# Layer 3's keys, values and query-weight blocks made among the expert tiles of layer 2

**Profile.** One profiled execution on the slowest core, in us unless ns is written; L12 is line 12 of the kernel. 1 busy time (PEld: TensorE's weight loads), 2 busy tenths in 40 slices (PEclk: granted clock), 3 DMA queues, 4 the chain that ended last, 5 costly groups with the idle time before them and its releaser, 6 DMA issues. The chain is left out here.

```text
span 993.8 us, 14420 instructions
## 1 busy us (share of the span) xinstructions
PE 749.6 (75%) x4788; PEld 524.2 (53%) x4788; DVE 594.6 (60%) x1362; ACT 385.0 (39%) x790; POOL 328.1 (33%) x368
## 2 busy tenths in 40 slices
PE   6896789882696755796869858999677738885894
PEld 4575434542685633785459713233256637663784
DVE  5784645625456785539657856777166564965442
ACT  3332345554343311244443405766411123342373
POOL 0354220100751413654006523001017730330674
PEclk9998688995897975797879967999979978995797
DMA  9504151015554100110000151310221122101113
GB/s 402 204 1 123 37 156 42 10 39 217 162 176 147 70 0 22 40 53 10 1 1 1 38 122 67 86 26 2 106 69 53 51 59 108 63 1 43 41 52 96
DMA packets 47302, 74.41 MB, mean 75 GB/s; under 512 B 5552, under 2 KB 37616, under 8 KB 46736
## 3 DMA queue, kind: packets, MB, share of 16 engines
q1 hardware_dynamic: 42304, 63.40, 19.8%
q0 software_dynamic: 4928, 10.10, 3.3%
HBM read 57.75 MB, written 21.63 MB: 80 GB/s over the span
## 5 line engine op out<-in xcount | busy, mean ns | idle before, releaser
L1555 DVE TENSOR_REDUCE arena<-psum 128x2 f32<-128x1024 f32 (+3 forms) x128 | 127.1, 1021 | 77.1 <-PE psum L2341 47.4
L1063 ACT ACTIVATE arena<-psum 128x512 f32<-128x512 f32 (+3 forms) x256 | 115.9, 516 | 82.8 <-PE psum L2354 45.4
L820 POOL TENSOR_TENSOR arena<-arena,small 128x616 f32<-128x616 f32 x56 | 67.9, 1215 | 146.4 <-DVE small L1484 146.1
L856 POOL DMA_INDIRECT arena<-tokens_in,row_i x77 | 76.7, 996 | 97.2 <-DVE row_i L1862 54.7
L2338 PE MATMUL psum<-arena 72*128 72x512 bf16 (+3 forms) x256 | 82.7, 394 | 25.2 <-DMA arena<-parts_q 12.3
L2257 PE MATMUL psum<-values_out_all,arena 128*128 128x128 f32 x560 | 77.7, 287 | 27.8 <-ACT arena L1027 27.8
L2257 PEld LDWEIGHTS psum<-values_out_all,arena 128*128 128x128 f32 x560 | 68.4, 195 | 37.6 <-ACT arena L1027 36.4
L861 POOL DMA_INDIRECT sorted_out<-arena,row_i x77 | 76.2, 989 | 36.4 <-issue 16.5
L1014 ACT ACTIVATE arena<-arena 128x616 f32<-128x616 f32 x56 | 40.2, 717 | 108.2 <-DVE arena L1480 108.2
L2598 PE MATMUL psum<-arena,wexp 128*128 128x128 f32 x488 | 71.3, 292 | 13.8 <-DVE arena L1935 4.9
L2351 PE MATMUL psum<-arena 75*128 75x512 bf16 (+3 forms) x256 | 75.8, 361 | 4.8 <-DMA arena<-arena 3.1
(11 more groups left out here) (350 smaller groups left out, 1455.6 us busy)
## 6 DMA issues: line engine op xcount, KB each, us to landing
arena<-experts SPq DMA_DIRECT2D x24, 514.0 KB, 6.1
parts_k<-wexp SPq DMA_DIRECT2D x12, 384.0 KB, 2.8
arena<-parts_k SPq DMA_DIRECT2D x48, 96.0 KB
arena<-parts_q SPq DMA_DIRECT2D x48, 96.0 KB
wexp<-experts SPq DMA_DIRECT2D x8, 514.0 KB, 4.8
arena<-rows SPq DMA_DIRECT2D x8, 512.0 KB, 8.5
arena<-sorted_out SPq DMA_DIRECT2D x14, 256.0 KB, 3.4
tokens_in<-values_out_all SPq DMA_DIRECT2D x6, 512.0 KB, 5.1
```

Source lines behind the costliest of these rows:

```text
L820: pool.tensor_tensor(e, e, inv, ALU.mult).then_inc(e_mul, 1)
L856: pool.indirect_dma_start(r["xin"][:, j % 8 * P:(j % 8 + 1) * P], None, tokens_in[l], bass.IndirectOffsetOnAxis(ap=row_i[:, j:j + 1], axis ...
L1063: act.activation(p_self[:, n % 2, kt % 2, j, lo:S], bank(t_bank("keys", c, k), lo, S), ACT.Exp, scale=DS ** -0.5).then_inc(ut_ok, 1)
L1555: dve.tensor_reduce(top[:, x % 2, qt, j:j + 2], src, AX_X, ALU.max, negate=True).then_inc(us_ok, 1)
```

**Timings so far.**

- timed, median: 998.53 us
- profiled execution, its own time: 995.85 us
- span of the profile: 993.8 us
- TensorE (PE) busy: 749.6 us, 75%
- VectorE (DVE) busy: 594.6 us, 60%
- ScalarE (ACT) busy: 385.0 us, 39%
- GpSimd (POOL) busy: 328.1 us, 33%
- mean granted TensorE clock: 0.857

**Task.**

```python
# layer 2, mixture of experts: two of eight experts for each token, and a shared one
shared = swiglu(h2, sh_gate, sh_up, sh_down)
gate = jnp.einsum('td,edf->etf', h2, e_gate)
up = jnp.einsum('td,edf->etf', h2, e_up)
eout = jnp.einsum('etf,efd->etd', jax.nn.silu(gate) * up, e_down)
spec = jnp.einsum('etd,te->td', eout, combine)
x = x + (X + shared + spec)      # cut: residuals of the block and of the layer

# layer 3, cross-attention: 16 heads of 64
q = jnp.einsum('bnd,ed->bne', layernorm(x), Wq)
k = jnp.einsum('bmd,ed->bme', context, Wk)
v = jnp.einsum('bmd,ed->bme', context, Wv)
sim = jnp.einsum('bhid,bhjd->bhij', q, k) * scale
out = jnp.einsum('bhij,bhjd->bhid', jax.nn.softmax(sim, axis=-1), v)
x = x + out @ Wo.T + bo
```

**Patch.** Of `prep(3)`, the keys, the values and the "a" products move into the tile loop of layer 2. After the output of tiles 5 to 10 TensorE makes three groups of keys and three of values, after tiles 12, 14, 16 and 18 one "a" product each. They use banks 6 and 7, which are free once VectorE has added the shared expert's output; a new semaphore tells TensorE of that. ScalarE copies each of them out after the SiLU of the next tile, the values too, which VectorE split before. What is left of `prep(3)` after the tiles is "w" and "vw". The hunk with the semaphore's name is left out here.

```diff
@@ -438,6 +438,16 @@
 
         def pair_banks():
             return [(0, 0, 3), (1, 3, 6), (2, 6, 8)]
+
+        def early3(j):
+
+            steps = {5: ("k", 0), 6: ("k", 1), 7: ("k", 2), 8: ("v", 0), 9: ("v", 1), 10: ("v", 2),
+                     12: ("a", 0), 14: ("a", 1), 16: ("a", 2), 18: ("a", 3)}
+            return steps.get(j, (None, 0))
+
+        def early_bank(kind, i):
+
+            return 6 + (i + (kind == "v")) % 2
 
         def own_blocks(dst, l, first, last, which):
 
@@ -926,9 +936,9 @@
 
             def prep(l):
                 keys, values, out_rows = prepared(l)
-                if l in (1, 3):
+                if l == 1:
                     act.wait_ge(k_ps, KEYS_PS[l] + 1)
-                    for n, first, last in pair_banks()[0:2 if l == 1 else 3]:
+                    for n, first, last in pair_banks()[0:2]:
                         last = min(last, XATTN[l]["G"])
                         for which in range(2):
                             ins = act.activation(own_blocks(keys, l, first, last, which), pair_source(n, first, last), ACT.Copy,
@@ -942,8 +952,8 @@
                                                  ACT.Copy, scale=w("halfmask", which, which + 1))
                     ins.then_inc(v_own, 1)
                 parts = prep_parts(l)
-                entry = 0
-                for n, (b, half) in enumerate(parts if l != 2 else ()):
+                entry = len(parts) if l == 3 else 0
+                for n, (b, half) in enumerate(parts if l in (0, 1) else ()):
                     act.wait_ge(a_ps, FIRST_A[l] + n + 1)
                     src = prep_slot(l, entry) * BANK
                     act.activation(halves_of(keys_of_tokens[:, 0:B * len(parts) // B * HALF], l)[:, b, half, :],
@@ -1143,6 +1153,26 @@
                 act.wait_ge(gT_ps, [1, 2, 0, 3][l])
                 act.activation(gatesT[0:E_, :], psum[0:E_, GB[l] * BANK:(GB[l] + 2) * BANK], ACT.Copy).then_inc(gT_ok, 1)
 
+            def early_copy(kind, i):
+
+                if kind is None:
+                    return
+                held_in(act, 4)
+                keys, values, _ = prepared(3)
+                if kind == "a":
+                    b, half = prep_parts(3)[i]
+                    act.wait_ge(a_ps, FIRST_A[3] + i + 1)
+                    act.activation(halves_of(keys_of_tokens[:, 0:4 * HALF], 3)[:, b, half, :],
+                                   psum[:, 6 * BANK:6 * BANK + HALF], ACT.Copy).then_inc(a_ok, 1)
+                    return
+                dst, ready, at, done = (keys, k_ps, KEYS_PS[3], k_own) if kind == "k" else (values, v_ps, 3, v_own)
+                _, first, last = pair_banks()[i]
+                act.wait_ge(ready, at + i + 1)
+                for which in range(2):
+                    ins = act.activation(own_blocks(dst, 3, first, last, which), pair_source(early_bank(kind, i), first, last),
+                                         ACT.Copy, scale=w("halfmask", which, which + 1))
+                ins.then_inc(done, 1)
+
             def experts2():
 
                 r, before = R[2], tiles_before(2)
@@ -1158,6 +1188,7 @@
                     if j >= 2:
                         act.wait_ge(d_h, 2 + before + j - 1)
                     act.activation(r["sg"][:, j % 2 * 256:j % 2 * 256 + 256], bank(2 + j % 2, 0, 256), ACT.Silu).then_inc(sg_ok, 1)
+                    early_copy(*early3(j - 1))
                 act.preload_act_table(ACT.Exp)
                 act.wait_ge(g_sub, 2)
                 act.activation(M["gc"][:, 0:64], M["gc"][:, 0:64], ACT.Exp).then_inc(g_exp, 1)
@@ -1418,8 +1449,6 @@
                     mask_term()
                 if l == 2:
                     own_keys(l)
-                elif l == 3:
-                    own_values(l)
                 if l in (0, 3):
                     values_through(l)
                 if L["qk_norm"]:
@@ -1964,7 +1993,8 @@
                         centre_weights(j)
                     if l == 2 and j == 3:
                         dve.wait_ge(sh_out, B)
-                        step.then(dve.tensor_tensor(x_res[:, :], x_res[:, :], psum[:, 6 * BANK:8 * BANK], ALU.add))
+                        dve.tensor_tensor(x_res[:, :], x_res[:, :], psum[:, 6 * BANK:8 * BANK], ALU.add).then_inc(sum_ok, 1)
+                        dve.wait_ge(sum_ok, 1)
                     elif j == 3:
                         dve.wait_ge(sent, 16 * sum(TOPK[m] for m in SORTED if m <= l))
                         add_biases(l)
@@ -2116,14 +2146,16 @@
                                       wk[:, n * BANK:(n + 1) * BANK], start=True, stop=True)
                     last.then_inc(kn_ps, 1)
                 else:
-                    for g in range(G):
+                    for g in range(G if l != 3 else 0):
                         last = mm(bank((0 if l else 7) + g // 3, g % 3 * 154, g % 3 * 154 + 154), wk[:, g * P:(g + 1) * P], cT,
                                   start=True, stop=True)
-                    last.then_inc(k_ps, 1)
-                for g in range(G):
+                    if l != 3:
+                        last.then_inc(k_ps, 1)
+                for g in range(G if l != 3 else 0):
                     last = mm(bank([6, 3, 4, 3][l] + g // 3, g % 3 * 154, g % 3 * 154 + 154), wv[:, g * P:(g + 1) * P], cT,
                               start=True, stop=True)
-                last.then_inc(v_ps, 1)
+                if l != 3:
+                    last.then_inc(v_ps, 1)
                 parts = prep_parts(l)
                 kinds = ([] if l == 2 else ["a"] * len(parts)) + ["w"] * len(parts) + ["vw"] * len(parts)
 
@@ -2135,8 +2167,8 @@
                         pe.wait_ge({"a": a_ok, "w": w_ok, "vw": vw_ok}[kind], first + i + 1)
                     return prep_slot(l, entry) * BANK
 
-                entry = 0
-                if l != 2:
+                entry = len(parts) if l == 3 else 0
+                if l in (0, 1):
                     if l:
                         pe.wait_ge(k_own, l + 2)
                     for b, half in parts:
@@ -2151,7 +2183,7 @@
                                       halves_of(keys, l)[:, b, half, lo:hi], start=True, stop=True)
                         last.then_inc(a_ps, 1)
                         entry += 1
-                pe.wait_ge(v_own, l + 1)
+                pe.wait_ge(v_own, 6 if l == 3 else l + 1)
                 for b, half in parts:
                     first = slot(entry)
                     for lo, hi, i in pieces(G > 1):
@@ -2549,6 +2581,34 @@
                 mm(bank(0, 0, N), w("after"), M["m12"][:, 64:64 + N], start=True, stop=True)
                 mm(bank(0, 0, N), w("ones"), sums[:, 64:64 + N], start=False, stop=True, skip_group_check=True).then_inc(g_loc, 1)
 
+            def early(kind, i):
+
+                if kind is None:
+                    return
+                held_in(pe, 4)
+                pe.wait_ge(sum_ok, 1)
+                if kind == "a":
+                    b, half = prep_parts(3)[i]
+                    pe.wait_ge(k_own, 4 + 3)
+                    pe.wait_ge(v_own, 3 + 3)
+                    if i:
+                        pe.wait_ge(a_ok, FIRST_A[3] + i)
+                    for lo, hi, part in pieces(True):
+                        g = 4 * half + part
+                        last = mm(psum[:, 6 * BANK + lo:6 * BANK + hi], w("x3_wq", g * P, (g + 1) * P),
+                                  halves_of(prepared(3)[0], 3)[:, b, half, lo:hi], start=True, stop=True)
+                    last.then_inc(a_ps, 1)
+                    return
+                if kind == "k" and i == 2:
+                    pe.wait_ge(k_own, 4 + 1)
+                if kind == "v":
+                    pe.wait_ge(*[(k_own, 4 + 2), (k_own, 4 + 3), (v_own, 3 + 1)][i])
+                _, first, last_g = pair_banks()[i]
+                for g in range(first, last_g):
+                    last = mm(bank(early_bank(kind, i), (g - first) * 154, (g - first + 1) * 154),
+                              w("x3_wk" if kind == "k" else "x3_wv", g * P, (g + 1) * P), w("ctxT"), start=True, stop=True)
+                last.then_inc(k_ps if kind == "k" else v_ps, 1)
+
             def shared_hidden(b):
 
                 if b:
@@ -2647,6 +2707,8 @@
                     if j + 1 < n:
                         hidden(j + 1)
                     output(j)
+                    if l == 2:
+                        early(*early3(j))
 
             def turned_gates(l):
                 E_ = MOE[l]["E"]
```

More of the change, by code:

```diff
@@ L336, in program @@
             "g_sub g_exp g_m g_loc gate_ok gT_ps gT_ok b2_ps b2_ok")
-        sh_in, sh_ps, sh_sg, sh_ok, sh_out, sg_ok = sems("sh_in sh_ps sh_sg sh_ok sh_out sg_ok")
+        sh_in, sh_ps, sh_sg, sh_ok, sh_out, sg_ok, sum_ok = sems("sh_in sh_ps sh_sg sh_ok sh_out sg_ok sum_ok")
         n_sq, n_max, n_inv, n_pow, n_ok, n_gv, n_gvT, n_diag, n_row, n_s2 = sems(
```

**Forecast.** The prediction took the seam between layers 2 and 3, the values' split and TensorE's products before the scores, to bound the chain. 16.1 - 0.7 - 0.8 = 14.6 us saved gave 984.0 us, range 980.5 to 989.0.

**Outcome.** The kernel now needs 1.6% less time.

The changed kernel takes 980.95 us (median of 4 runs, 978.61 to 984.53), the kernel before 998.91 us in the same comparison. The ratio is 0.9836, with a 95% interval of 0.9812 to 0.9859. A second comparison on another occasion gave 981.57 against 996.24 us, ratio 0.9857 (0.9832 to 0.9883). So the gain is 15 to 18 us, and the forecast of 984.0 us, with its range of 980.5 to 989.0, held. Ratios and intervals are of the fast runs of both kernels (an execution of the kernel before at 1238.88 us, for instance, is left out), so a ratio can differ a little from that of the two medians.

A forecast was written before the change was run, and what follows sets the result against it.

The forecast's parts named there:

- the whole piece: Seam of layers 2 and 3: values' split (3.33 us), then TensorE from 821.40 to 837.22, all on the chain ending last.
- the first score, 3.1 us behind the normed x: Layer 3: after 818.03 only x's turning and VectorE's four copies remain; scores start at about 821.1, 16.1 us less.
- the slow clock, 0.8 us: Layer 3's first scores: the first matmuls after the wait run slow, and that now falls on them, costing 0.8 us.
- the tiles have room: Layer 2's tiles: GpSimd sets the pace, most of 10.6 us added TensorE work falls into gaps; 0.7 us cost.
- The feared end on the other side: Tiles 5 to 18 each some 1.3 us longer, costing 18 us, about 1001 us; chance of over 0.2% slower 0.02.
- 32 matmuls: Added in the tiles, like those of the "a" products; with four products of 1.48 us an estimated 10.6 us.

**Why the prediction was right, and where its terms were off.**

**The main cause.** In the kernel before, VectorE split layer 3's values only behind the layer norm of x. Until then they lay in PSUM, in a bank that the second of the four query-weight blocks is written to, so that most of the preparation of keys and values on TensorE came behind the norm, though none of it needs x. With the split given to ScalarE right behind that of the keys, and nothing moved among the tiles, the kernel took 981.27 us beside 981.57 us for the full change and 996.24 us for the kernel before. The place among the tiles, which gives the change its name, adds nothing to this that can be measured: with the keys and the query-weight blocks moved there and the values' split left behind the norm, the ratio was 0.9978 (0.9952 to 1.0004), and the third of VectorE's maxima over layer 3's scores came 28.59 us behind rstd, the norm's last step on GpSimd, against 28.51 us before.

That the two kernels take the same time is the outcome of a gain and a loss. Made among the tiles, keys and values leave the stretch between the last scatter and rstd 1.5 us shorter (12.64 against 14.14 us), but TensorE then idles ahead of the scores and its slow clock costs 3.0 us behind rstd (15.48 against 12.47 us); the rest lies in stretches where the programs are alike. With ScalarE also copying the turned values, the kernel took 981.28 us with keys and values made behind the tiles, ratio 0.9865 (0.9824 to 0.9905), and 976.66 and 975.96 us with them made among the tiles, ratios 0.9810 and 0.9793 (0.9785 to 0.9835 and 0.9755 to 0.9831). So there the place among the tiles seems to pay, but the two forms were never run side by side, and the traces show only 1.5 of its some 5 us in this seam.

**Right: that the whole piece was on the chain.** The forecast saw that the split (3.33 us) and all up to the scores, from 821.40 to 837.22, stood between the normed x and the scores. From rstd to the first score matmul it was 23.04 us before and 8.36 us after, 14.7 us less. It did not see that the split alone was the gate. It took the move into the tiles to be needed, while TensorE stood idle for 15 us behind the tiles and could do the same work there.

**Right but for the clock: the first score, 3.1 us behind the normed x.** The forecast let the scores wait for VectorE's four copies of the turned values, which gave 3.1 us (16.1 us saved); they started 4.5 us behind it. The wait that ended last was another: there are three pairs of banks for four parts, so the fourth part waited for VectorE's first copy, and the turned x behind it in TensorE's order. But that wait by itself is hardly longer. In the kernel with the split alone moved the chain goes through the same copy and the same fourth part, at full clock, and its scores start 3.2 us behind the normed x. What is missing is the clock: from the fourth part to the first score it took 2.38 us there and 3.73 us in the changed kernel. So the 3.1 us were nearly met by a wait that the forecast did not have, which is luck. The wait can also be removed: with these copies on ScalarE the third maximum came 3.2 us earlier and the kernel took 976.66 against 981.57 us.

**Mis-sized: the slow clock, 0.8 us.** Behind 11.17 us of idle time the granted clock was 0.50 (1.2 of 2.4 GHz) from 821.2 to 829.6 us. Ahead of the first score that cost 1.35 us, as just told. The first eight scores took 4.61 us, where eight took 2.41 us at full clock, and from the first score to the third maximum it was 7.12 us after and 5.47 us before, another 1.65 us. Together these are 3.0 us, which is also the distance between the changed kernel and the one with the split alone moved (15.48 and 12.47 us from rstd to the third maximum). The forecast's own lines said more than 0.8 us: 30 matmuls took 6.18 us where three times 1.48 us are 4.44 us, a loss of 1.7 us. It gave no reason for the smaller figure. With 64 unused matmuls reaching up to the fourth part the clock stayed at 1.00 and eight scores took 2.41 us, in the same place and beside the same weight loads. The Trainium skill, in "TensorE: Matmul & The Clock Gate", Part 1, says that the half clock is the default state and that activity releases it. The traces agree as far as 1.00 behind those 64 matmuls and 0.50 in the changed kernel go, but work shortly before was not always enough: with 36 unused matmuls ahead of the turned x and gaps of 0.4 to 1.1 us behind them, the scores ran at full clock in one execution and at 0.50 in another.

**Right: the tiles have room.** Expected were 0.7 us, measured none: 58.37 us before and 58.22 us after from the first gather to the last scatter, though TensorE's busy share rose from 78% to 96% (15.65 and 19.24 of 20 us). GpSimd's gathers and scatters set the pace: 16 in those 20 us in both. The feared end on the other side, tiles 1.3 us longer each, is far off: with the added matmuls issued twice all tiles together took only 3.2 us longer.

**The sum.** Predicted: 16.1 - 0.7 - 0.8 = 14.6 us. The traces give 14.7 us to the first score, of which 1.65 us are given back in the slow scores (13.03 us are left), and 0.15, 0.99 and 0.72 us saved in the tiles, between the last scatter and rstd, and behind the third maximum, together 14.89 us. The errors cancelled, and this part of the hit is luck: the slow clock took 3.0 us where 0.8 us were priced, while the tiles cost nothing where 0.7 us were priced, and two small gains (1.7 us) had not been counted. The timed difference was 18.0 us in one comparison and 14.7 us in the next.

**Open.** The 0.99 us between the last scatter and rstd: this stretch took 13.6 to 14.1 us in the three kernels that make keys and values behind the tiles, and 12.6 to 12.9 us in all others but the one with doubled matmuls (13.4). The difference lies ahead of the load back of the results: its first DMA is issued 3.1 to 3.8 us behind the start of the last scatter in those four, and 2.4 us in all others. What delays it was not tried. The 0.72 us behind the third maximum are within what that stretch varies by where nothing was changed (149.99 to 152.42 us in all traces).

**What to carry to other kernels.**

Before work that doesn't depend on the running result is moved into another stage, ask why it waits where it is: one instruction in a busy engine's queue (here the values' six splits on VectorE behind a norm) can hold work for which TensorE had been idle all along. Work taken off the chain right behind an idle stretch of TensorE can bring nothing, since the next work inherits the slow clock: 6 us of products left the chain here and the rest took as much longer. When a ring of buffers is shorter by one than the parts that go through it, look at which engine frees the first buffer: here its copy stood behind the norm in VectorE's queue and held the last part and all behind it, though all products were early.

**What the runs showed that I had not expected.**

- How long the half clock lasts behind an idle stretch differs much. Fully busy, TensorE stayed at 0.50 from 818 to 829 us in the kernel with the late values' split, while in the kernel before a stretch that began at 821.40 was at 0.50 up to 825, at 0.74 on average between 825 and 827 and at 1.00 behind it.
- The clock can fall when TensorE is busy again. Behind 3.6 us of idle time it was still 1.00 for 1.5 us of matmuls and then 0.52. One program had the first scores at full clock in one execution and at half in another, with idle times of at most 1.1 us ahead of them in both.
- A matmul in f32 shows as two records in the profile: the 64 unused matmuls of 128x128 are 128 records in 14.29 us, 0.223 us a matmul. The forecast's "32 matmuls" at 0.148 us are 32 records, that is 16 matmuls; its sum of 10.6 us is not touched by that.
- Stages that are the same in all programs end at different times: the first gather of layer 2's tiles lay between 736.15 and 746.67 us. A gain of 15 us is read more surely from that landmark (14.83 and 14.89 us in two traces) than from the spans (13.4 and 11.3 us).
